# A decoder layer on eight cores: layer norm's last step with the deviation as a second tensor operand, and every engine's steps in a new order

## The chip, the cores and the metric

The kernel runs on one Trainium2 chip, on 8 cores, four to a die. Each core has its own matrix engine (TensorE, PE in the profile; its weight loads are PEld), VectorE (DVE), ScalarE (ACT), GpSimd (POOL) and SyncE (SP), which issues the DMAs here. The cores share nothing: each gets 4 of the 32 batch entries and all the weights. The metric is the device time in microseconds of the slowest core.

## The reference

One decoder layer in float32, with a layer norm behind each of its three parts. `x` is (32, 112, 256), the context (32, 375, 256); 16 heads of 16 channels.

```python
q = x @ Wq + bq
kv_latent = gelu(x @ Wkd + bkd); lat = kv_latent[..., :64] + kv_latent[..., 64:]
k, v = split(lat @ Wku + bku)                       # self-attention through a latent of 64
x = layernorm(x + softmax(causal(q k^T / 4)) v @ Wo + bo)

q = x @ Wq2 + bq2;  k, v = split(ctx @ Wkv + bkv)   # cross-attention, 375 keys
x = layernorm(x + softmax(q k^T / 4 - slope[h] * |distance|) v @ Wo2 + bo2)

probs = softmax(x @ router_w.T); top-2 of 8 experts # every expert is computed, two are kept
out = sum_k (x @ expert[k] + probs[k]) * weight[k]
x = layernorm(x + out)                              # (x - mean) / sqrt(var + 1e-5), no gain
```

## The kernel before

Each core works on its four batch entries `b` = 0 to 3, as one straight program per engine. An engine's program is a list of small steps, written out by hand as a tuple such as `(turned_self, 1, 3)`: the step's function and its arguments, the batch entry first. An engine runs its list strictly in order; between engines there are semaphores, and each step begins with the waits that it needs. So a step that waits holds up everything behind it in its list, even what is ready. A second table, `BANKS`, gives each TensorE product one of the eight PSUM banks; `take` (line 361) makes a step wait until the bank's previous content has been read out. Two strings, `TAKEN_SELF` and `TAKEN_CROSS`, say for each turned tile of probabilities whether ScalarE ("a") or VectorE ("v") copies it out of PSUM.

The way of one batch entry through self-attention: `latent`, `queries_self`, `keys_self` and `values_self` project (for entries 2 and 3 together, "unit" 2); `scores_self(b)` makes the products of all 16 heads into four banks; `max_self(b, r)` on VectorE moves one of them to SBUF with the causal mask and takes the row extremes; `lower_self` on GpSimd subtracts them; `exps_self` on ScalarE takes exponentials; `turned_self(b, r)` on TensorE transposes; `take_self` copies the result (ScalarE or VectorE); `weighted_self(b)` multiplies by the values. Then `out_self_turned`, `att_self`, `att_self_turned` and `out_self` normalise, turn and project. `residual_self` (line 927, VectorE) adds x and gathers mean and variance; GpSimd's `norm_self` (line 1130) takes the deviation's inverse `rstd` by a power (line 1127); VectorE's `norm_self` (line 936) calls `layernorm` (line 919) and writes `x1`. `x1_turned(b)` and `queries_cross(b)` lead into cross-attention. Its keys and values (`keys_cross(b, g)`, two steps; `values_cross(b, c)`, three) depend on the context alone and serve as filling anywhere earlier. Cross-attention runs in four quads `j` of four heads: `scores_cross`, `max_cross`, `exps_cross`, `turned_cross`, `take_cross`, `weighted_cross`. The experts follow (`x2_turned`, `router`, `experts_pair`), entry by entry, with the last products at the very end of TensorE's list.

Expert weights are used as a sum of two parts. `weights(k)`, k = 0 to 3, makes them for two experts: ScalarE rounds 128x1024 values to the first part (line 672), GpSimd subtracts this from the original for the second (line 1121). SyncE's list gives the order of the loads; `load_ctx(b)` for b of 2 and 3 waits until the buffer's keys and values have been computed, and what stands behind it in the list (`load_x(3)`, `stage_weights(1)` and so on) waits with it.

The layer norm's last step, as it is before, with `y`, `mv` (mean) and `rstd` all in SBUF and the two statistics as per-row scalars:

```python
return nc.vector.tensor_scalar(dst[:], y[:], mv[n - 1][:, 0:1], rstd[n - 1][:, 0:1],
                               ALU.subtract, ALU.mult)
```

In the order before, GpSimd has `(norm_self, 0), (weights, 0), (bias_x1, 0)` in a row; VectorE has `(residual_self, 0), (norm_self, 0), (max_self, 2, 0)`; TensorE has `(turned_self, 1, 3), (x1_turned, 0), (scores_self, 2)`.

Of the kernel before, what the change touches and what calls it, by code (L numbers as in the profile page):

```python
# [14 lines left out]
ALL_BATCH, T, C = 32, 112, 256  # L15
# [27 lines left out]
    ("atr_s", 0): 5, ("atr_s", 1): 2, ("atr_s", 2): 6, ("atr_s", 3): 7, ("atr_x", 0): 6, ("atr_x", 1): 2,  # L43
    ("atr_x", 2): 0, ("atr_x", 3): 6, ("ks", 0): 0, ("ks", 1): 1, ("ks", 2): 5, ("kx", 0, 0): 6, ("kx", 0, 1): 3,
    ("kx", 1, 0): 4, ("kx", 1, 1): 4, ("kx", 2, 0): 7, ("kx", 2, 1): 3, ("kx", 3, 0): 2, ("kx", 3, 1): 0,
    ("lat", 0): 0, ("lat", 1): 1, ("lat", 2): 6, ("logits", 0): 0, ("logits", 1): 7, ("logits", 2): 2,
    ("logits", 3): 7, ("moe", 0, 0): 3, ("moe", 0, 1): 3, ("moe", 0, 2): 3, ("moe", 0, 3): 1, ("moe", 1, 0): 3,
# [1245 lines left out]
```

How the kernel before makes its waits and increments, by code:

```python
        def since(eng, semaphore, n):  # L243
            if n > 0:
                eng.wait_ge(semaphore, n)
# [7 lines left out]
        def awaited(eng, constants):  # L254
            eng.wait_ge(loaded[constants], n_const[constants])
# [29 lines left out]
        @block.sync  # L286
# [43 lines left out]
            def stage_weights(k):  # L330
                if k == 0:
                    sp.wait_ge(s["lat_mm"], len(UNITS))
                    sp.wait_ge(s["qs_mm"], len(UNITS))
                since(sp, s["weights_lo"], k - 1)
                sp.dma_start(w_stage[k % 2][:], w_staged[k]).then_inc(staged[k % 2], 16)
# [7 lines left out]
            def store(b):  # L343
                sp.wait_ge(s["out_sb"], b + 1)
                sp.dma_start(out[b], y3[:]).then_inc(stored, 16)
            for step, *at in (
                (load_columns,), (load_xT, 0), (load_queries,), (load_keys,), (load_causal,), (load_xT, 1),
                (load_xT, 2), (load_values,), (load_eye,), (load_ctx, 0), (load_kv,), (load_outs,),
                (load_bias_rows,), (load_x, 0), (load_distance,), (load_ctx, 1), (load_x, 1), (load_x, 2),
                (stage_weights, 0), (load_ctx, 2), (load_x, 3), (stage_weights, 1), (load_ctx, 3),
                (stage_weights, 2), (stage_weights, 3), (store, 0), (store, 1), (store, 2), (store, 3),
            ):
                step(*at)
            sp.wait_ge(stored, nb * 16)
# [41 lines left out]
            def warm_up():  # L397
                pe.wait_ge(s["warm_set"], 1)
                ones = x1T[:].rearrange("p g t -> p (g t)").bitcast(BF16)
                for _ in range(WARM_UPS):
```

## Time and profile before

| | |
|---|---|
| median of 3 runs | 151.19 us (150.69 to 169.41) |
| the profiled execution | 150.49 us |
| its span, slowest of 8 cores | 148.7 us (146.7 to 148.7) |
| PE busy | 137.1 us, 92% |
| PEld busy | 106.6 us, 72% |
| DVE busy | 109.2 us, 73% |
| ACT busy | 94.8 us, 64% |
| POOL busy | 65.0 us, 44% |

The profiled execution's own time is the span of its slowest core and what lies around it (start and end of the program), 1.8 us here. An engine is busy while an instruction of its own runs; TensorE's matmuls overlap, so how long one step really takes TensorE is read from the start of one step to the start of the next. [...]

### The profile page before, as it was taken

To read this page: it belongs to the slowest core of one execution; us is meant where nothing else is said; L and a number is where in the kernel's file an instruction comes from. 1 tells how busy PE (TensorE), PEld (TensorE's weight loads), DVE (VectorE), ACT (ScalarE), POOL (GpSimd) and SP (SyncE) were. 2 spreads that over 40 slices of the span, in tenths; PEclk is the share of its full clock that TensorE was granted. 3 is DMA by queue.
4 is the path that set the end of the run, shared out by engine and by line. 5 is a ranking of instruction groups with operands and counts; after the bars stand their busy time and mean duration, and the time that the engine had idled before them with its cause. 6 is when DMAs were issued, how large, how long until landed. Compare 5 with 4: busy or idle time off the path is not lost.

```text
span 148.7 us, 4210 instructions; the slowest of 8 cores (146.7 to 148.7 us)
## 1 busy us (share of the span) xinstructions
PE 137.1 (92%) x1476; PEld 106.6 (72%) x1476; DVE 109.2 (73%) x457; ACT 94.8 (64%) x214; POOL 65.0 (44%) x93
## 2 busy tenths in 40 slices
PE   6897999959999999999999999999999999999920
PEld 2596887848567788778788878887887877777700
DVE  1059354446878789929886789989999777898992
ACT  3028949933589999998979488985788725102000
POOL 8408149766698599949064400004030111220401
PEclk9999999986999999999999999999999999999995
DMA  4899980000166131000000000000000001001011
GB/s 88 212 255 267 183 234 4 0 4 2 33 247 201 50 99 44 4 0 4 0 0 7 0 7 0 0 4 0 4 2 0 4 0 31 0 4 31 2 31 31
DMA packets 4020, 7.78 MB, mean 52 GB/s; under 512 B 576, under 2 KB 2480, under 8 KB 4000
## 3 DMA queue, kind: packets, MB, share of 16 engines
q1 hardware_dynamic: 4000, 7.51, 19.0%
q8 instruction: 12, 0.20, 0.5%
q14 instruction: 8, 0.07, 0.2%
HBM read 7.05 MB, written 0.46 MB: 51 GB/s over the span
## 4 chain that ended last, share of the span: by engine, by line
PE 79%; issue 9%; DMA 3%; DVE 3%; POOL 2%; SPq 1%; POOLq 0%; DVEq 0%
PE bank L386 24%; PE bank L555 15%; PE bank L568 8%; PE bank L544 8%; PE bank L393 7%; PE bank L470 4%; DMA wq<-in_w_queries_dram 3%; PE bank L458 3%; PE bank L481 3%; PE bank L374 2%; PE bank L380 2%; PE bank L447 2%; PE bank L438 1%; DVE acc L1035 1%; POOL rstd L1127 1%
## 5 line engine op out<-in xcount | busy, mean ns | idle before, releaser
L758 ACT ACTIVATE probs_x<-probs_x,nmax_x 112x375 f32<-112x375 f32 x64 | 35.4, 605 | 1.0 <-DVE nmax_x L948 0.9
L948 DVE CUSTOM_DVE_ANT_0 probs_x<-bank,distance_sb 112x375 f32<-112x375 f32 x64 | 31.8, 544 | 4.3 <-PE bank L544 3.8
L555 PE MATMUL bank<-eye_sb,probs_x 112*128 112x112 f32 (+1 forms) x192 | 27.8, 268 | 0.0
L1127 POOL TENSOR_TENSOR rstd<-veps,minus_half 112x1 f32<-112x1 f32 x12 | 6.6, 551 | 45.2 <-DVE veps L916 45.2
L675 ACT ACTIVATE probsT_x<-bank 128x448 f32<-128x448 f32 (+1 forms) x35 | 18.9, 544 | 11.5 <-PE bank L555 11.4
L555 PEld LDWEIGHTS bank<-eye_sb,probs_x 112*128 112x128 f32 (+1 forms) x192 | 22.0, 155 | 4.9 <-issue 3.0
L1144 POOL TENSOR_TENSOR probs_s<-probs_s,nmax_s 112x448 f32<-112x448 f32 x16 | 14.6, 933 | 12.3 <-DVE nmax_s L886 12.3
L886 DVE CUSTOM_DVE_ANT_0 probs_s<-bank,causal_sb 112x112 f32<-112x112 f32 x64 | 12.9, 269 | 6.8 <-PE bank L458 6.8
L393 PE MATMUL bank<-wexp_hi,x2T_lo 128*112 128x512 f32 x32 | 13.6, 424 | 0.0
L393 PE MATMUL bank<-wexp_lo,x2T_hi 128*112 128x512 f32 x32 | 12.6, 394 | 0.0
L386 PE MATMUL bank<-xwkv,ctxT 128*128 128x256 f32 (+1 forms) x48 | 12.6, 384 | 0.0
L568 PE MATMUL bank<-probsT_x,v_x 128*32 128x112 f32 (+1 forms) x384 | 12.6, 263 | 0.0
L393 PE MATMUL bank<-wexp_hi,x2T_hi 128*112 128x512 f32 x32 | 12.5, 392 | 0.0
L386 PE MATMUL bank<-ctxT,xwkv 128*128 128x375 f32 x32 | 11.6, 484 | 0.0
L568 PEld LDWEIGHTS bank<-probsT_x,v_x 128*32 128x32 f32 (+1 forms) x384 | 8.7, 110 | 2.8 <-issue 1.3
L1035 DVE SCALAR_TENSOR_TENSOR acc<-bank,coefficients,acc 112x256 f32<-112x256 f32 x20 | 8.8, 480 | 2.1 <-PE bank L393 2.0
L1121 POOL TENSOR_TENSOR wexp_lo<-w_stage,wexp_hi 128x1024 fp32r<-128x1024 f32 x4 | 9.5, 2368 | 2.0 <-ACT wexp_hi L672 2.0
L958 DVE COPY probsT_x<-bank 128x448 f32<-128x448 f32 (+1 forms) x13 | 8.1, 622 | 2.3 <-PE bank L555 2.0
L470 PE MATMUL bank<-eye_sb,probs_s 112*112 112x112 f32 x64 | 8.9, 261 | 1.0 <-issue 1.0
L470 PEld LDWEIGHTS bank<-eye_sb,probs_s 112*112 112x112 f32 x64 | 6.9, 133 | 3.2 <-issue 2.3
L710 ACT ACTIVATE probs_s<-probs_s 112x448 f32<-112x448 f32 x16 | 8.7, 571 | 0.0
L386 PEld LDWEIGHTS bank<-xwkv,ctxT 128*128 128x128 f32 (+1 forms) x48 | 8.1, 188 | 0.8 <-issue 0.2
(120 smaller groups left out, 280.4 us busy)
## 6 DMA issues: line engine op xcount, KB each, us to landing
w_stage<-in_w_staged_dram SPq DMA_DIRECT2D x4, 512.0 KB, 4.6
ctxT<-in_ctx_turned_dram SPq DMA_DIRECT2D x4, 375.0 KB, 5.2
w_outs_sb<-in_w_outs_dram SPq DMA_DIRECT2D x1, 768.0 KB, 9.3
xwkv<-in_w_kv_dram SPq DMA_DIRECT2D x1, 512.0 KB, 7.2
x_in<-in_x_dram SPq DMA_DIRECT2D x4, 112.0 KB, 11.4
out_dram<-y SPq DMA_DIRECT2D x4, 112.0 KB, 1.8
wq<-in_w_queries_dram SPq DMA_DIRECT2D x1, 256.0 KB, 5.1
wku<-in_w_keys_dram SPq DMA_DIRECT2D x2, 128.0 KB, 5.1
```

The costliest lines, as they stand in the source:

```text
L386: mm = pe.matmul(dst, lhsT(g), rhs(g), start=(g == 0), stop=(g == HALF - 1))
L393: mm = pe.matmul(dst, lhsT(l, g), rhs(r, g), start=(g == 0 and l == 1), stop=(g == HALF - 1 and l + r == 0))
L470: mm = pe.transpose(dst[0:T, j * T:(j + 1) * T], probs_s[r][:, j * T:(j + 1) * T], eye_f[0:T, 0:T])
L544: mm = pe.matmul(dst[r][0:T, 0:EVEN_KEYS], q_parts[b % 2][a][row:row + STRIP, head, m, :], k_parts[b % 2][c][row:row + STRIP, m, :], start ...
L555: mm = pe.transpose(dst[0:kn, r * T:(r + 1) * T], probs_x[quad % 3][:, r, k0:k0 + kn], eye_f[0:T, 0:T])
L568: mm = pe.matmul(held["ot", b][row:row + STRIP, j * T:(j + 1) * T], v_x[b % 2][0:kn, c, m * HEADS // 2 + 2 * r + head, :], probsT_x[quad % ...
L675: return nc.scalar.activation(dst, src, ACT.Copy)
L758: nc.scalar.activation(probs_x[quad % 3][:, r, :], probs_x[quad % 3][:, r, :], ACT.Exp, bias=nmax_x[:, quad % 3, r:r + 1], scale=-1.0).the ...
L886: last = nc.vector.tensor_tensor_reduce(out=probs_s[r][:, j * T:(j + 1) * T], in0=held["ss", b, r][0:T, j * T:(j + 1) * T], in1=causal_sb[ ...
L948: nc.vector.tensor_tensor_reduce(out=probs_x[quad % 3][:, r, :], in0=held["sx", b, j, r][0:T, 0:KEYS], in1=distance_sb[:], scale=-SLOPES[h ...
L1035: return nc.vector.scalar_tensor_tensor(out=dst[:], in0=src, scalar=coef[b % 2][:, e:e + 1], in1=before[:], op0=ALU.mult, op1=ALU.add)
L1144: nc.gpsimd.tensor_tensor(lowered, lowered, least, ALU.subtract).then_inc(s["lowered_s_sb"], 1)
```

## The change

Three things change; what is computed stays the same.

First, `layernorm` uses `scalar_tensor_tensor` with the mean as the per-row scalar and `rstd`, broadcast along the row, as a second tensor operand. It is called twelve times a core, for three norms of four batch entries.

Second, the lists of TensorE, ScalarE, VectorE and GpSimd stand in a new order (SyncE's is the same). TensorE's list holds the same 194 steps; the first 7 and the last 69 stand as before. The context's projections come earlier: `values_cross(0, ...)` ahead of and between the first turns, `keys_cross(0, 0)` and `keys_cross(0, 1)` around `weighted_self(0)`.

Third, `BANKS` is a new table throughout, and the two strings give VectorE 8 of the 16 copies of self-attention (5 before) and 15 of the 48 of cross-attention (13 before).

```diff
-TAKEN_SELF = "avaaaaaavaavvvaa"
-TAKEN_CROSS = "aaaaaaavaaavaavavavaaavaavvaavvaavavaavaaaaaaaaa"
+TAKEN_SELF = "vaavavavvaavaavv"
+TAKEN_CROSS = "vvaavvaaaaavavaaaavaavaavavaavvaavavaavaaaaaaaaa"
...
@@ TensorE's list
                 (latent, 0), (fill, 3), (queries_self, 0), (keys_self, 0), (queries_self, 1), (latent, 1),
-                (scores_self, 0), (values_self, 0), (keys_self, 1), (latent, 2), (queries_self, 2),
-                (turned_self, 0, 0), (keys_self, 2), (turned_self, 0, 1), (values_cross, 0, 0),
-                (turned_self, 0, 2), (values_cross, 0, 1), (turned_self, 0, 3), (scores_self, 1),
-                (weighted_self, 0), (values_cross, 0, 2), (out_self_turned, 0), (values_self, 1),
-                (keys_cross, 0, 0), (att_self_turned, 0), (values_self, 2), (turned_self, 1, 0),
-                (values_cross, 1, 0), (out_self, 0), (turned_self, 1, 1), (values_cross, 1, 1),
-                (turned_self, 1, 2), (values_cross, 1, 2), (turned_self, 1, 3), (x1_turned, 0), (scores_self, 2),
-                (weighted_self, 1), (values_self, 3), (queries_cross, 0), (out_self_turned, 1), (keys_cross, 0, 1),
...
+                (scores_self, 0), (keys_self, 1), (latent, 2), (values_self, 0), (queries_self, 2), (keys_self, 2),
+                (values_cross, 0, 0), (turned_self, 0, 0), (values_cross, 0, 1), (turned_self, 0, 1),
+                (values_cross, 0, 2), (turned_self, 0, 2), (keys_cross, 0, 0), (turned_self, 0, 3),
+                (scores_self, 1), (weighted_self, 0), (keys_cross, 0, 1), (out_self_turned, 0),
+                (values_cross, 1, 0), (turned_self, 1, 0), (values_self, 1), (att_self_turned, 0),
+                (turned_self, 1, 1), (values_cross, 1, 1), (out_self, 0), (turned_self, 1, 2),
+                (values_cross, 1, 2), (turned_self, 1, 3), (scores_self, 2), (weighted_self, 1), (x1_turned, 0),
+                (values_self, 2), (keys_cross, 1, 0), (out_self_turned, 1), (queries_cross, 0), (values_self, 3),
...
@@ ScalarE's list
-                (latent, 0), (keys_self, 0), (latent, 1), (values_self, 0), (keys_self, 1), (latent, 2),
-                (exps_self, 0, 0), (exps_self, 0, 1), (exps_self, 0, 2), (take_self, 0, 0), (keys_self, 2),
...
+                (latent, 0), (keys_self, 0), (latent, 1), (keys_self, 1), (latent, 2), (values_self, 0),
+                (exps_self, 0, 0), (exps_self, 0, 1), (keys_self, 2), (values_cross, 0, 0), (exps_self, 0, 2),
...
+                (exps_self, 1, 2), (values_cross, 1, 1), (exps_self, 1, 3), (weights, 0), (take_self, 1, 2),
+                (values_cross, 1, 2), (weights, 1), (out_self, 1), (x1_turned, 0), (values_self, 2),
...
             def layernorm(n, dst, y, b):
                 dve.wait_ge(s[f"rstd{n}"], b + 1)
-                return nc.vector.tensor_scalar(dst[:], y[:], mv[n - 1][:, 0:1], rstd[n - 1][:, 0:1],
-                                               ALU.subtract, ALU.mult)
+                return nc.vector.scalar_tensor_tensor(out=dst[:], in0=y[:], scalar=mv[n - 1][:, 0:1],
+                                                      in1=rstd[n - 1][:, 0:1].broadcast_to([T, C]),
+                                                      op0=ALU.subtract, op1=ALU.mult)
...
@@ VectorE's list
-                (max_self, 0, 3), (queries_self, 2), (take_self, 0, 1), (max_self, 1, 0), (max_self, 1, 1),
-                (max_self, 1, 2), (att_self, 0), (max_self, 1, 3), (residual_self, 0), (norm_self, 0),
...
+                (max_self, 0, 3), (queries_self, 2), (take_self, 0, 0), (take_self, 0, 3), (max_self, 1, 0),
+                (max_self, 1, 1), (max_self, 1, 2), (max_self, 1, 3), (att_self, 0), (take_self, 1, 1),
+                (residual_self, 0), (take_self, 1, 3), (norm_self, 0), (max_self, 2, 0), (max_self, 2, 1),
...
@@ GpSimd's list
-                (bias_x, 2), (keys_parts, 0, 0), (norm_self, 0), (weights, 0), (bias_x1, 0), (lower_self, 2, 0),
...
+                (lower_self, 1, 2), (lower_self, 1, 3), (keys_parts, 0, 1), (bias_x, 3), (norm_self, 0),
+                (weights, 0), (bias_x1, 0), (lower_self, 2, 0), (lower_self, 2, 1), (lower_self, 2, 2),
...
```

## Rows read from the trace of the kernel before

**Rows 1.** Cores: span from first to last instruction, mean granted TensorE clock.

```profile
core 0: 147.5 us, clock 0.989
...
core 3: 148.7 us, clock 0.976
core 4: 148.6 us, clock 0.977
core 5: 146.7 us, clock 0.988
```

**Rows 2.** Windows, core 3: length, then busy us by engine, clock, DMA, GB/s.

```profile
29.80:32.00 2.20, 0.58 (x5) 0.20 (x2) 1.73 (x1) 0.78 (x2) 1.97 (x2) 1.00 0.00 0
32.00:35.90 3.90, 3.78 (x67) 3.16 (x67) 2.23 (x23) 0.81 (x2) 1.61 (x3) 0.56 0.02 4
35.90:60.00 24.10, 24.06 (x256) 17.69 (x254) 19.64 (x98) 21.29 (x46) 20.03 (x22) 1.00 0.33 104
60.00:142.00 82.00, 81.95 (x923) 64.22 (x922) 69.16 (x251) 53.70 (x127) 23.83 (x41) 1.00 0.02 6
```

**Rows 3.** Timeline, core 3, first gap: start, us, engine, line, what, idle before.

```profile
12.38 1.68 PE L386 MATMUL bank<-xT,wq 128*128 128x224 f32 x8
...
13.04 1.28 ACT L710 ACT_TABLE_LOAD   x1
...
14.34 1.51 ACT L710 ACTIVATE probs_s<-probs_s 112x448 f32<-112x448 f32 x3
...
15.01 0.56 PE L470 MATMUL bank<-eye_sb,probs_s 112*112 112x112 f32 x4 [0.96 <-issue]
```

**Rows 4.** Timeline, core 3, second gap, from `out_self(0)` to `queries_cross(0)`.

```profile
26.07 1.03 PE L386 MATMUL bank<-w_outs_sb,attT_s 128*112 128x256 f32 x4
26.93 0.55 PE L470 MATMUL bank<-eye_sb,probs_s 112*112 112x112 f32 x4
...
29.03 2.35 POOL L1121 TENSOR_TENSOR wexp_lo<-w_stage,wexp_hi 128x1024 fp32r<-128x1024 f32 x1
29.10 2.43 DVE L921 TENSOR_SCALAR x<-y,mv,rstd 112x256 f32<-112x256 f32 x1 [0.68 <-POOL rstd L1127]
...
29.45 0.55 PE L470 MATMUL bank<-eye_sb,probs_s 112*112 112x112 f32 x4
...
31.63 0.38 PE L374 MATMUL bank<-eye_sb,x 112*128 112x112 f32 x2 [1.62 <-issue]
...
36.09 1.04 PE L386 MATMUL bank<-x1T,w_outs_sb 128*128 128x112 f32 x8
```

**Rows 5.** Timeline, core 0, TensorE: `x1_turned(0)` and `queries_cross(0)`.

```profile
31.93 0.38 PE L374 MATMUL bank<-eye_sb,x 112*128 112x112 f32 x2 [1.62 <-issue]
...
34.84 1.04 PE L386 MATMUL bank<-x1T,w_outs_sb 128*128 128x112 f32 x8
```

**Rows 6.** Line 921, core 3: count, duration ns min/median/max, first and last start.

```profile
L921 DVE TENSOR_SCALAR x<-y,mv,rstd x8: 407/409/2427, 29.1 to 133.8; 112x256 f32<-112x256 f32 x8
```

**Rows 7.** Groups of instructions, core 3: count, busy us, mean ns, idle before.

```profile
L895 DVE COPY probsT_s<-bank 112x448 f32<-112x448 f32 x5 | 3.0, 618 | 1.4 <-PE bank L470 1.4
...
L1042 DVE SCALAR_TENSOR_TENSOR acc<-acc,shift 112x256 f32<-112x256 f32 x4 | 1.9, 478 | 0.1
```

**Rows 8.** Timeline, core 3, TensorE alone: steps whose starts give their lengths.

```profile
15.42 0.94 PE L438 MATMUL bank<-latT,wku 128*128 128x224 f32 x4
16.19 0.55 PE L470 MATMUL bank<-eye_sb,probs_s 112*112 112x112 f32 x4
16.57 1.04 PE L386 MATMUL bank<-xwkv,ctxT 128*128 128x256 f32 x4
17.45 0.55 PE L470 MATMUL bank<-eye_sb,probs_s 112*112 112x112 f32 x4
...
19.20 1.05 PE L458 MATMUL bank<-k_s,q_s 32*112 32x112 f32 x32
20.18 0.97 PE L481 MATMUL bank<-probsT_s,v_s 112*32 112x112 f32 x32
21.08 1.12 PE L386 MATMUL bank<-xwkv,ctxT 128*119 128x256 f32 x4
```

More of the change, by code:

```diff
@@ L42 @@
 BANKS = {
[L43 to L47, printed above, removed]
@@ L623, in _ @@
-                (turned_self, 2, 1), (keys_cross, 1, 1), (scores_cross, 0, 1), (turned_self, 2, 2),
-                (turned_cross, 0, 0, 0), (turned_self, 2, 3), (turned_cross, 0, 0, 1), (keys_cross, 2, 0),
-                (scores_self, 3), (weighted_self, 2), (turned_cross, 0, 0, 2), (x1_turned, 1), (keys_cross, 2, 1),
-                (scores_cross, 0, 2), (out_self_turned, 2), (turned_self, 3, 0), (queries_cross, 1),
-                (turned_cross, 0, 1, 0), (att_self_turned, 2), (weighted_cross, 0, 0), (turned_cross, 0, 1, 1),
@@ L628, in _ @@
-                (turned_self, 3, 1), (scores_cross, 0, 3), (turned_self, 3, 2), (turned_cross, 0, 1, 2),
-                (out_self, 2), (turned_self, 3, 3), (turned_cross, 0, 2, 0), (scores_cross, 1, 0),
-                (weighted_cross, 0, 1), (weighted_self, 3), (keys_cross, 3, 0), (x1_turned, 2),
-                (turned_cross, 0, 2, 1), (keys_cross, 3, 1), (queries_cross, 2), (turned_cross, 0, 2, 2),
-                (scores_cross, 1, 1), (turned_cross, 0, 3, 0), (out_self_turned, 3), (turned_cross, 0, 3, 1),
@@ new lines, in _ @@
+                (scores_cross, 0, 0), (turned_self, 2, 2), (keys_cross, 2, 0), (scores_cross, 0, 1),
+                (turned_self, 2, 3), (x1_turned, 1), (keys_cross, 2, 1), (scores_self, 3), (weighted_self, 2),
+                (queries_cross, 1), (turned_cross, 0, 0, 0), (turned_cross, 0, 0, 1), (out_self_turned, 2),
+                (turned_self, 3, 0), (turned_cross, 0, 0, 2), (turned_self, 3, 1), (turned_cross, 0, 1, 0),
+                (scores_cross, 0, 2), (turned_cross, 0, 1, 1), (att_self_turned, 2), (turned_self, 3, 2),
@@ new lines, in _ @@
+                (weighted_cross, 0, 0), (turned_cross, 0, 1, 2), (out_self, 2), (scores_cross, 0, 3),
+                (weighted_cross, 0, 1), (turned_cross, 0, 2, 0), (turned_self, 3, 3), (turned_cross, 0, 2, 1),
+                (turned_cross, 0, 2, 2), (keys_cross, 3, 0), (x1_turned, 2), (scores_cross, 1, 0),
+                (weighted_self, 3), (queries_cross, 2), (scores_cross, 1, 1), (turned_cross, 0, 3, 0),
+                (out_self_turned, 3), (turned_cross, 0, 3, 1), (keys_cross, 3, 1), (att_self_turned, 3),
@@ L798, in _ @@
-                (exps_self, 1, 3), (keys_cross, 0, 0), (values_cross, 1, 0), (weights, 0), (take_self, 1, 1),
-                (values_cross, 1, 1), (take_self, 1, 2), (values_cross, 1, 2), (take_self, 1, 3), (x1_turned, 0),
-                (out_self, 1), (values_self, 3), (exps_self, 2, 0), (exps_self, 2, 1), (exps_self, 2, 2),
-                (keys_cross, 0, 1), (att_self_turned, 1), (keys_cross, 1, 0), (exps_self, 2, 3),
-                (exps_cross, 0, 0, 0), (exps_cross, 0, 0, 1), (exps_cross, 0, 0, 2), (exps_cross, 0, 0, 3),
@@ new lines, in _ @@
+                (exps_self, 0, 3), (values_cross, 0, 1), (take_self, 0, 1), (values_cross, 0, 2),
+                (take_self, 0, 2), (keys_cross, 0, 0), (out_self, 0), (exps_self, 1, 0), (keys_cross, 0, 1),
+                (exps_self, 1, 1), (take_self, 1, 0), (values_cross, 1, 0), (att_self_turned, 0), (values_self, 1),
+                (exps_self, 1, 2), (values_cross, 1, 1), (exps_self, 1, 3), (weights, 0), (take_self, 1, 2),
+                (values_cross, 1, 2), (weights, 1), (out_self, 1), (x1_turned, 0), (values_self, 2),
@@ new lines, in _ @@
+                (keys_cross, 1, 0), (exps_self, 2, 0), (exps_self, 2, 1), (att_self_turned, 1), (values_self, 3),
+                (exps_self, 2, 2), (keys_cross, 1, 1), (take_self, 2, 1), (exps_self, 2, 3), (take_self, 2, 2),
+                (exps_cross, 0, 0, 0), (exps_cross, 0, 0, 1), (keys_cross, 2, 0), (exps_cross, 0, 0, 2),
+                (exps_cross, 0, 0, 3), (x1_turned, 1), (exps_cross, 0, 1, 0), (exps_cross, 0, 1, 1),
+                (keys_cross, 2, 1), (exps_cross, 0, 1, 2), (exps_cross, 0, 1, 3), (weights, 2), (out_self, 2),
@@ L837, in _ @@
+                (router, 3),
             ):
```

201 lines of the change are left out of this document (99 added, 102 removed), and 62 rows, old and new, of the table BANKS.

## The prediction

> **What bounds the kernel now.** I read the cores first. The slowest, core 3, took 148.7 us from first to last instruction, core 4 took 148.6, and the six others 146.7 (core 5) to 147.5 (core 0); the two slow ones also have the lower mean TensorE clock [rows 1]. So something costs about 1.5 us on two cores and not on the rest. The sum below is made against this profiled execution, which took 150.49 us, 1.8 more than its longest span; the median of the runs shown is 151.19 and the fastest 150.69, so my number stands 0.2 to 0.7 us on the low side of such figures.
>
> Next the windows of core 3. From 35.9 to 60 us TensorE is busy 24.06 of 24.10 us, and from 60 to 142 us 81.95 of 82.00 [rows 2]. There is nothing to win there but TensorE work, and the change removes none. The two windows ahead of it are different: 0.58 us busy of 2.20, and then 3.90 us at a mean granted clock of 0.56, that is mostly at 1.2 GHz in place of 2.4. VectorE in 35.9 to 60 us is busy 19.64 of 24.10, so it has 4.46 us to spare there. After 142 us TensorE has nothing left.
>
> Then the timeline, gap by gap. **The first gap** is 0.96 us, ahead of the first turn of the self-attention's exponentials at 15.01: ScalarE loads its table from 13.04 and starts the exponentials at 14.34, and TensorE, done with `queries_self(2)`, has that turn as its next step [rows 3]. **The second gap** lies at 29.83 to 31.63. `turned_self(1, 3)` starts at 29.45; a step of this kind takes 0.38 us, from start to start [rows 8], so TensorE could go on at 29.83, but its next step, `x1_turned(0)`, starts at 31.63: 1.80 us lost. What it waits for is the layer norm's last step on VectorE, TENSOR_SCALAR at 29.10, which took 2.43 us [rows 4] where the same instruction has a median of 0.41 [rows 6]. It did not compute for 2.43 us: GpSimd's subtraction of `weights(0)` (line 1121) started 0.07 us before it and took 2.35, and VectorE ended 0.15 us after that [rows 4]. VectorE was held by GpSimd for 2.02 us. **The half clock** comes right behind: from `x1_turned(0)` to `queries_cross(0)` core 3 needs 31.63 to 36.09, 4.46 us [rows 4]; core 0, with the same gap but its clock at full, needs 31.93 to 34.84, 2.91 us [rows 5]. The difference, 1.55 us, is what sets cores 3 and 4 apart.
>
> **The change, part by part.**
>
> *The new instruction.* SCALAR_TENSOR_TENSOR over 112x256 with all operands in SBUF took 0.478 us, against 0.41 for the old one [rows 6, 7]: 0.07 us more, twelve times. Ten of the twelve lie beside TensorE work. The last two, of the last batch's cross-attention and of the output, stand where TensorE or the end waits for them: +0.14 us. Whether GpSimd holds the new form too, no row tells: the trace has no long VectorE instruction with two tensor operands in SBUF beside a long one of GpSimd. So the price of a hold is bounded by 0 and by the 2.02 us above. I take 0, as the nearest row of that form (line 1042) shows no hold, and keep the other end as the first rival.
>
> The Trainium skill, "SBUF — State Buffer", section "Who interferes with whom", says that a Vector instruction in a two-port mode, and also one with two SBUF inputs, contends with a GpSimd instruction that reads SBUF, and that the later of the two blocks until the first is done. By that rule the new form is no better than the old one, and the time would be that of the first rival below. The trace agrees for the old form (2.43 us beside 0.41); no run here shows the new one.
>
> *The first gap.* The new TensorE order puts `keys_self(2)` and `values_cross(0, 0)` between `queries_self(2)` and the first turn: 0.77 and 0.88 us from start to start [rows 8], 1.65 of work over a wait of 0.96. ScalarE's list up to the first exponentials holds the same six steps, with `values_self(0)` moved from fourth to last; TensorE delivers that one before ScalarE is through with the others, so the turn is no later than now. Price: -0.96 us. The cover needs the context and its weights at about 14.8, 1.7 us ahead of the 16.57 at which they are first used now, without a wait [rows 8]; if they have not landed by then, at most the 0.96 us stays.
>
> *The second gap.* Let s be the start of `out_self(0)`, now 26.07 [rows 4]. The norm can start at s + 3.03 (29.10), and without a hold x1 is there at s + 3.44. From the start of `out_self(0)` to `x1_turned(0)` TensorE now has `out_self(0)` itself 0.86, a turn 0.38, values 0.88, a turn 0.38, `scores_self(2)` 0.98, `weighted_self(1)` 0.90 [rows 4, 8]: s + 4.38. VectorE now has the copy `take_self(1, 3)` (0.62 [rows 7]) ahead of the norm; it waits for the second of these turns, which is over at s + 0.86 + 0.38 + 0.88 + 0.55 = s + 2.67, so the norm starts at s + 3.3 (2.67 + 0.62) and x1 is there at s + 3.8. That is 0.6 us before TensorE asks. Behind the norm in VectorE's list stand the four `max_self(2, ...)`, whose scores end at s + 3.5, so they lose at most 0.3 us. Price: -1.80 us. With no gap I expect no half clock: -1.55 us on the slowest core.
>
> *All else in new order.* The 194 TensorE steps are the same, and so is the number of changes between the small-tile steps (scores, weighted values) and full-array steps (32 each way), the last 69 steps stand in the old order, and so does the end of every other queue that matters. SyncE's list is unchanged, but what releases it moves: `load_ctx(2)` and `stage_weights(1)` wait for `keys_cross(0, 1)`, which is now right behind `weighted_self(0)`; they come earlier, never later. The copies out of PSUM that VectorE takes rise from 18 to 23: six more up to the first entry's cross-attention, nearly all ahead of 60 us, and one fewer later. Six at 0.62 us are 3.7 us, into its 4.46 us to spare [rows 2, 7]. Each can make TensorE wait briefly, as its queue is in order. The bounds for all such short waits are 0 (TensorE's 0.04 us in the 24.10 now) and 0.96, the one wait for a chain of this kind that the trace has. Nothing says which is nearer: I take the middle, +0.5 us, and keep both.
>
> **Sum:** -0.96 - 1.80 - 1.55 + 0.14 + 0.5 = -3.67; 150.49 - 3.67 = **146.8 us**.
>
> **The rivals.**
>
> *The new form is held too* (the edit changes nothing about the hold). GpSimd's list keeps `weights(0)` right behind its part of the norm, so its subtraction again starts just ahead of VectorE, at s + 2.96. Now the norm ended 2.50 us after that start; with 0.07 more x1 comes at s + 5.53. TensorE asks at s + 4.38: a gap of 1.2 us in place of 1.80. For it: the queues stand as they did, and TENSOR_SCALAR was held. Against it: the hold is shown for that instruction alone, and GpSimd must have its operand by then, which ScalarE's half of `weights(0)` delivers only some tenths before; if that is late, VectorE goes first. Time: 148.0, and 149.5 where the gap brings the half clock back on some core.
>
> *VectorE becomes the bound* between 15 and 60 us. If the six copies meet none of its spare time, TensorE waits 3.7 us more; if this comes in two pieces as long as the gap that now precedes the half clock, each brings 1.55: 146.8 + 3.7 + 3.1 = 153.6, slower than now. It decides at 3.7 us of added waits and half clock together. For it: 81% busy now, and a shorter stretch to fit into. Against it: 4.46 us spare are more than 3.7.
>
> **How the numbers follow.** Forecast 0.46 (145.5 to 147.9), new form held 0.40 (0.25 without half clock, 0.15 with), VectorE the bound 0.09, the remaining 0.05 spread near no change. The low end takes the short waits at 0 and gives back the 0.8 us by which undisturbed cores differ anyhow (146.7 to 147.5 [rows 1]); the high end is the held case with half clock, with 0.2 us for the runs' median. Range 145.5 to 149.7. A measurement of this kernel can tell 2% from no change, about 3.0 us; faster than that means under 148.2. The forecast case is (0.44), and half of the held case without half clock (0.13): faster 0.57, same 0.37, slower 0.06.
>
> **What would show it.** Right: no row of TensorE idle between 12 and 40 us above 0.5 us; the granted clock 1.0 in every window before the tail on all cores, which then agree to within 1 us; all layer norm instructions at 0.48 us; the end of the last expert product 3.5 to 4.5 us earlier. Held form: one of the twelve at about 2.5 us next to line 1121. VectorE bound: TensorE's window from 32 to 56 us with several waits released by VectorE's copies. I am wrong if the gap at x1 stays with an unheld norm, or if TensorE is no longer full between 40 and 95 us, where I have only the sums of the present order to go by.

## The result, and the profile after

The changed kernel takes 149.63 us, median of 6 runs (149.57 to 150.33); the kernel before took 151.44 in the same comparison. The ratio is 0.991, 95% interval 0.988 to 0.994: faster, but by less than 1%, which at a limit of 2% counts as no change, where I had forecast 146.8. The 151.44 is the median of six runs with the one of 169.41 among them, which belongs to a slower state and which the ratio leaves out. The profiled execution took 149.65 us against 150.49.

The cores come first again. Line by line against [rows 1]:

```profile
core 0: 147.1 us, clock 0.993
...
core 3: 147.4 us, clock 0.989
core 4: 147.3 us, clock 0.990
core 5: 147.9 us, clock 0.991
```

Cores 3 and 4 no longer stand apart, and no core has the low mean clock. But the six cores that had not been disturbed before (146.7 to 147.5) now take 147.1 to 147.9. Only the two slow cores have won.

The windows of core 3, the columns as in [rows 2], the last one ending at 140 us:

```profile
29.80:32.00 2.20, 2.08 (x67) 1.61 (x64) 1.97 (x2) 1.11 (x2) 2.20 (x2) 1.00 0.08 32
32.00:35.90 3.90, 2.81 (x13) 1.63 (x14) 3.90 (x32) 1.83 (x5) 3.49 (x5) 1.00 0.00 0
35.90:60.00 24.10, 23.82 (x282) 18.16 (x281) 21.84 (x96) 20.49 (x44) 21.53 (x22) 1.00 0.21 63
60.00:140.00 80.00, 79.65 (x887) 61.83 (x886) 67.33 (x245) 52.22 (x124) 19.27 (x36) 1.00 0.02 5
```

The first number behind each length is TensorE. The clock stays at 1.00 (it was 0.56 in the second window). The idle time has not gone: 1.09 us are missing in the second window, 0.28 in the third, 0.35 in the fourth, where 0.04 and 0.05 were missing before. VectorE (third number) went from 19.64 to 21.84 of 24.10.

The first gap, core 0, TensorE alone: `queries_self(2)`, `keys_self(2)`, `values_cross(0, 0)` and the first turn follow each other without a break, where [rows 3] had 0.96 us idle.

```profile
12.33 1.68 PE L386 MATMUL bank<-xT,wq 128*128 128x224 f32 x8
13.84 0.92 PE L438 MATMUL bank<-latT,wku 128*128 128x224 f32 x4
14.60 1.03 PE L386 MATMUL bank<-xwkv,ctxT 128*128 128x256 f32 x4
15.46 0.55 PE L470 MATMUL bank<-eye_sb,probs_s 112*112 112x112 f32 x4
```

The second gap, core 0, all engines; it answers [rows 4]:

```profile
29.66 0.62 DVE L894 COPY probsT_s<-bank 112x448 f32<-112x448 f32 x1 [0.35 <-PE bank L470]
...
29.92 2.37 POOL L1122 TENSOR_TENSOR wexp_lo<-w_stage,wexp_hi 128x1024 fp32r<-128x1024 f32 x1
...
30.20 2.37 DVE L920 SCALAR_TENSOR_TENSOR x<-y,mv,rstd 112x256 f32<-112x256 f32 x1
...
30.54 0.97 PE L481 MATMUL bank<-probsT_s,v_s 112*32 112x112 f32 x32
...
32.67 0.38 PE L374 MATMUL bank<-eye_sb,x 112*128 112x112 f32 x2 [1.16 <-issue]
```

The new form is held as the old one was: 2.37 us, ending 0.28 us after GpSimd's subtraction. The copy out of PSUM at 29.66 overlaps the same subtraction and takes its usual 0.62. `weighted_self(1)` takes 0.91 from start to start where nothing waits behind it (e3 below), so TensorE could go on at 31.45 and starts `x1_turned(0)` at 32.67: 1.22 us lost, where it was 1.80 before. Of line 920's instructions one is long, as of line 921's in [rows 6]:

```profile
L920 DVE SCALAR_TENSOR_TENSOR x<-y,mv,rstd x8: 475/485/2370, 30.2 to 131.6; 112x256 f32<-112x256 f32 x8
```

Two things are new. TensorE waits shortly in five places between 33 and 65 us; the largest, core 0 (`queries_cross(2)`'s read-out on VectorE, and the turn that waits for its bank):

```profile
62.88 1.30 DVE L871 TENSOR_SCALAR q_x<-bank,columns_sb 128x112 f32<-128x112 f32 x4
...
63.47 0.60 PE L555 MATMUL bank<-eye_sb,probs_x 112*128 112x112 f32 x4
...
64.33 0.51 PE L380 MATMUL bank<-eye_sb,o_s 128*112 128x128 f32 x3 [0.26 <-DVE q_x L871]
```

`turned_cross(0, 3, 0)` takes 0.38 and `out_self_turned(3)` starts 0.86 after it. And near the end VectorE stops where the profile shows nothing that it waits for. Core 0, VectorE alone, first the kernel after, then the same two instructions of the kernel before:

```profile
134.99 0.17 DVE L995 CAST idxf<-idx 112x2 f32<-112x2 uint32 x1
135.44 0.48 DVE L1035 SCALAR_TENSOR_TENSOR acc<-bank,coefficients,acc 112x256 f32<-112x256 f32 x1 [0.28 <-issue]
```

```profile
135.88 0.17 DVE L995 CAST idxf<-idx 112x2 f32<-112x2 uint32 x1
135.96 0.48 DVE L1035 SCALAR_TENSOR_TENSOR acc<-bank,coefficients,acc 112x256 f32<-112x256 f32 x1
```

From start to start 0.45 us in place of 0.08, on all 8 cores.

**A measure that is steadier than the span.** On the cores of these profiles `scores_self(0)` starts anywhere from 8.7 to 11.3 us, because the loads ahead of it land at different times (core 0 of e4 waits 1.64 us for one and starts at 11.18). So I compare two lengths: the **stretch** from the start of `scores_self(0)` to the end of TensorE's last product, and the **tail** from there to the end of the span. For core 0 of the changed kernel the rows of TensorE are

```profile
9.60 1.05 PE L458 MATMUL bank<-k_s,q_s 32*112 32x112 f32 x31
...
139.46 0.39 PE L393 MATMUL bank<-wexp_hi,x2T_hi 128*112 128x512 f32 x1
```

which gives 139.85 - 9.60 = 130.25. In most of the kernels the eight cores agree within about 0.1 us; apart from the half clock, the cores of before spread over 0.28, and one core of e7 is 1.07 longer. Medians over the cores, in us:

| kernel | median | before in its comparison | ratio, 95% interval | stretch | tail |
|---|---|---|---|---|---|
| before | | 150.4 to 151.4 | | 130.67 (cores 3, 4: 132.35, 132.08) | 6.71 |
| after | 149.63 | 151.44 | 0.991 (0.988 to 0.994) | 130.24 | 7.22 |
| e1_old_form | 149.19 | 150.62 | 0.990 (0.987 to 0.993) | 130.04 | 7.06 |
| e2_form_alone | 150.96 | 150.62 | 1.003 (1.000 to 1.005) | 130.75 (three cores 132.3 to 132.6) | 6.85 |
| e3_after_swap | 148.13 | 150.62 | 0.984 (0.980 to 0.987) | 128.65 | 7.21 |
| e4_before_swap | 147.72 | 150.62 | 0.980 (0.976 to 0.983) | 128.70 | 6.69 |
| e5_shift | 148.68 | 150.57 | 0.989 (0.984 to 0.993) | 130.22 | 6.85 |
| e6_banks | 148.81 | 150.57 | 0.990 (0.986 to 0.993) | 129.74 | 7.22 |
| e7_all_three | 147.67 | 150.57 | 0.981 (0.977 to 0.986) | 128.55 | 6.85 |
| e8_before_fill | 147.41 | 150.57 | 0.979 (0.975 to 0.984) | 128.68 | 6.70 |
| e9_att_first | 147.63 | 150.75 | 0.982 (0.978 to 0.987) | 128.72 | 6.85 |
| e10_att_old_form | 147.23 | 150.75 | 0.977 (0.973 to 0.981) | 128.44 | 6.70 |
| e11_halves | 149.69 | 150.75 | 0.994 (0.992 to 0.997) | 130.64 | 7.21 |
| e12_copy_back | 147.19 | 150.49 | 0.977 (0.973 to 0.981) | 128.48 | 6.85 |
| e13_second_hold | 147.77 | 150.38 | 0.982 (0.978 to 0.986) | 128.87 | 6.85 |
| e14_second_hold_old | 147.43 | 150.38 | 0.979 (0.976 to 0.982) | 128.68 | 6.71 |

On the undisturbed cores stretch and tail together went from 137.4 to 137.45: nothing. On core 3 they went from 139.03 to 137.4, the 1.6 us of the half clock. That is the whole gain. The other runs agree: of the 536 cores in 67 runs of the kernel before, 200 had a mean clock of 0.975 to 0.980, as cores 3 and 4 in [rows 1], and the rest 0.985 to 0.994; of the 48 in the six runs of the changed kernel none was below 0.982.

### The profile page after: what moved, and what is told of

Read it like the earlier page. It is cut to its first block, busy times and chain, and to the rows that moved or that the text cites. A ratio compares the mean times of both kernels' runs of the same rounds, so it can differ in the third digit from the quotient of the medians.

```text
span 147.9 us, 4213 instructions; the slowest of 8 cores (147.1 to 147.9 us)
## 1 busy us (share of the span) xinstructions
PE 136.3 (92%) x1476; PEld 105.3 (71%) x1476; DVE 112.7 (76%) x462; ACT 92.8 (63%) x209; POOL 65.0 (44%) x93
## 4 chain that ended last, share of the span: by engine, by line
PE 73%; issue 10%; DVE 7%; DMA 4%; POOL 2%; SPq 1%; POOLq 0%; DVEq 0%
PE bank L386 23%; PE bank L555 14%; PE bank L568 8%; PE bank L393 7%; PE bank L544 7%; DMA xT<-in_x_turned_dram 4%; PE bank L470 4%; PE bank L458 3%; PE bank L374 2%; PE bank L380 2%; PE bank L481 2%; DVE probs_s L885 2%; DVE q_x L871 1%; PE bank L447 1%; SPq L289 1%
## 5 line engine op out<-in xcount | busy, mean ns | idle before, releaser
L675 ACT ACTIVATE probsT_x<-bank 128x448 f32<-128x448 f32 (+1 forms) x33 | 17.7, 544 | 11.1 <-PE bank L555 10.7
L958 DVE COPY probsT_x<-bank 128x448 f32<-128x448 f32 (+1 forms) x15 | 9.2, 622 | 1.4 <-PE bank L555 1.2
L894 DVE COPY probsT_s<-bank 112x448 f32<-112x448 f32 x8 | 5.0, 620 | 5.9 <-PE bank L470 5.9
L854 DVE SCALAR_TENSOR_TENSOR q_s<-bank,columns_sb 128x224 f32<-128x224 f32 (+1 forms) x6 | 2.9, 524 | 8.0 <-PE bank L386 8.0
```

The lines of the kernel that those rows point to most:

```text
L675: return nc.scalar.activation(dst, src, ACT.Copy)
```

## The experiments

### Is it the form or the place that is held?

e1 puts the old instruction into the new order, e2 the new one into the old order (the diff is the one of `layernorm`, undone or alone).

> The changed kernel's new order with the old TENSOR_SCALAR in the layer norm. Theory A (the hold belongs to the place, GpSimd's subtraction of weights(0) just ahead, and takes either form): the first of the twelve again takes 2.3 to 2.4 us, TensorE again waits 1.1 to 1.2 us ahead of x1_turned(0), and only the end gets shorter, by 2 x 0.07 = 0.14 us and up to 0.2 with what is queued behind: 149.4 to 149.6 where the changed kernel took 149.6. Theory B (the old form escapes in the new order, or the new form is what costs): that norm takes 0.41, the gap goes, and the time falls by about 1.1 to 148.5.

> The kernel before with the new SCALAR_TENSOR_TENSOR alone, every order and bank as before. Theory A (the new form is held like the old one): the first norm takes 2.4 to 2.5 us next to line 1121, the gap ahead of x1_turned(0) stays at 1.8 us (the end of the hold is set by GpSimd), cores with the half clock behind it are still there, and the time is that of before plus about 0.15 from the last two norms: ratio 1.000 to 1.002. Theory B (the new form is free of the hold, and what held it in the changed kernel was something of the new order): norm 0.48, gap under 0.2, half clock gone, 148 to 149.

Line 920 of e1 (core 0), then line 921 of e2 (core 0):

```profile
L920 DVE TENSOR_SCALAR x<-y,mv,rstd x8: 403/410/2296, 29.6 to 130.8; 112x256 f32<-112x256 f32 x8
```

```profile
L921 DVE SCALAR_TENSOR_TENSOR x<-y,mv,rstd x8: 476/481/2559, 28.5 to 131.8; 112x256 f32<-112x256 f32 x8
```

Theory A holds in both. Either form is held in either order, and nothing of the hold hangs on the edit. In e2 three cores fell to the half clock again, with the gap that [rows 4] shows:

```profile
core 2: 148.9 us, clock 0.978
core 3: 149.1 us, clock 0.976
...
core 7: 148.2 us, clock 0.979
```

What the new form costs was too small in both expectations. With the old form the changed kernel is 0.36 us shorter, 0.20 in the stretch and 0.16 in the tail. Of the 0.20, 0.13 come at `x1_turned(0)`: the held norm ends 0.28 us after GpSimd's instruction with the new form (after, e2) and 0.15 after it with the old one (before, e1). The other 0.07 come ahead of `x2_turned(3)`, at the norm that TensorE waits for there. As a ratio e2 is 1.0025 (1.0004 to 1.0047).

### Is the hold the whole second gap?

e3 and e4 exchange two steps in GpSimd's list, in the new and in the old kernel:

```diff
-(weights, 0), (bias_x1, 0), (lower_self, 2, 0)
+(bias_x1, 0), (weights, 0), (lower_self, 2, 0)
```

> The changed kernel with one exchange in GpSimd's list: bias_x1(0) ahead of weights(0). bias_x1(0) waits for x1, so that the long subtraction can only start when the first norm is done. Theory A (the 1.05 to 1.2 us ahead of x1_turned(0) are the hold and nothing else): the first norm takes 0.48, x1_turned(0) follows weighted_self(1) without a wait, max_self(2) comes 2 us earlier and with it the two short waits at 33 to 35 us (0.17 and 0.19) go; TensorE's end comes 1.0 to 1.4 us earlier and the time is 148.2 to 148.7. Theory B (another wait stands close behind the hold): the gap shrinks but the end of TensorE's last product moves by under 0.5 us; named as suspects are GpSimd's lower_self(2, .) that now start 0.4 later.

> The kernel before with the same exchange in GpSimd's list (bias_x1(0) ahead of weights(0)), old form and old order. Theory A: the first norm takes 0.41, x1 comes 2.0 us earlier, the gap of 1.80 us ahead of x1_turned(0) shrinks to under 0.2, no core shows the half clock behind it: undisturbed cores 1.6 to 1.8 us shorter, cores 3 and 4 by 3.2; time about 148.0 (from 151.2 to 151.4), which would be faster than the changed kernel with two lines of order. Theory B (TensorE needs the new order to use an earlier x1, something else is late next): the gap shrinks to 0.5 to 1.2 us and the time lies between 149 and 150.5.

Timeline of e4, core 0:

```profile
30.62 0.41 DVE L921 TENSOR_SCALAR x<-y,mv,rstd 112x256 f32<-112x256 f32 x1 [0.68 <-POOL rstd L1127]
30.96 0.55 PE L470 MATMUL bank<-eye_sb,probs_s 112*112 112x112 f32 x4
31.11 0.73 POOL L1173 TENSOR_TENSOR x_in<-x,bias_rows_sb 112x256 f32<-112x256 f32 x1 [0.53 <-DVE x L921]
31.35 0.35 PE L374 MATMUL bank<-eye_sb,x 112*128 112x112 f32 x2
...
31.79 2.37 POOL L1121 TENSOR_TENSOR wexp_lo<-w_stage,wexp_hi 128x1024 fp32r<-128x1024 f32 x1
```

In e4 the norm takes 0.41, and the turn of x1 follows `turned_self(1, 3)` 0.39 later, without a wait. `bias_x1(0)` needs x1, so the long subtraction can only come behind the norm. The same place in e3, core 0:

```profile
30.47 0.48 DVE L920 SCALAR_TENSOR_TENSOR x<-y,mv,rstd 112x256 f32<-112x256 f32 x1
...
30.80 0.97 PE L481 MATMUL bank<-probsT_s,v_s 112*32 112x112 f32 x32
...
31.71 0.41 PE L374 MATMUL bank<-eye_sb,x 112*128 112x112 f32 x2
```

Theory A in both kernels: the stretch falls by 1.97 us in e4 and by 1.59 in e3 (the gap's 1.22 and the two short waits behind it), and no core of e4 shows the half clock. **With the hold gone the two kernels have equally long stretches**, 128.65 and 128.70, and e3's tail is 0.52 longer. New order and new form together, the filled first gap included, are worth nothing net. As the form costs the stretch 0.19 to 0.28 where nothing holds it long (e10 and e14 below), the order alone gains some 0.2 us, by estimate. Two entries of one list, exchanged in the kernel before, do 2% where the change did 0.9%.

### VectorE's stop near the end

In the changed kernel the stop sits between the same two records of VectorE's sequence on every core. e5 puts instructions ahead of everything:

```diff
+            for k in range(7):
+                nc.vector.memset(spare[:, k:k + 1], 0.0)
             awaited(dve, "columns")
```

> The changed kernel with seven tiny memsets of a spare tile at the head of VectorE's program, where it is idle for 6 us; everything behind them is 7 instructions later in its queue. In the changed kernel VectorE stands still for 0.28 us in front of the weighted sum at 135.4 us, with no semaphore open, at the same place of its instruction sequence (between the 571st and the 572nd record) on all 8 cores, and on none of the kernel before, which has five instructions fewer. Theory A (the stop belongs to a position in the instruction stream, so that adding instructions moves it): the stop at this weighted sum goes, it lands seven instructions earlier, where VectorE waits for the router's logits anyway; the time from the last TensorE product to the end falls from 7.2 to 6.8 us, the rest is unchanged: 149.2 to 149.3. Theory B (the stop belongs to this instruction and its neighbours on the other engines): 7.2 us stay.

The same place in e5 (core 0, VectorE; the lines are three further down):

```profile
135.03 0.17 DVE L998 CAST idxf<-idx 112x2 f32<-112x2 uint32 x1
135.11 0.48 DVE L1038 SCALAR_TENSOR_TENSOR acc<-bank,coefficients,acc 112x256 f32<-112x256 f32 x1
```

Theory A: the stop is gone, the tail falls from 7.22 to 6.85, the stretch stays (130.22). The 0.14 that remain over the tail of before are the new form's (e10 and e14 get back 0.15 and 0.14), two norms' worth. So seven more instructions save 0.37 us. e1, e3, e6 and e11, with the same number of VectorE instructions as the changed kernel, have the stop too; e7, e9, e10 and e12 to e14, with the memsets, do not, nor has the kernel before. That the stop is the fetching of instructions is argued, not shown: the profile's table of DMA queues has two instruction queues with 20 packets in the run, and the stop went with the count of instructions. The Trainium skill, "Runtime: NRT & Kernel Launch", section "Instruction fetch mechanics", says that an engine's instructions are fetched in blocks while it runs, and that the cost of crossing a block's end is mostly hidden. If the stop is of that kind, 0.37 us of it were not hidden here, at a place where VectorE had nothing else to wait for.

### The short waits: banks, order or load?

Each of four waits (0.17 and 0.30 us at 33 to 35, 0.30 at 52, 0.47 at 64) starts a step 0.14 us after VectorE had emptied the bank it was given. The second I had put at 0.19, too small: the step ahead of it takes 1.56 us from start to start here and 1.26 in e3 and e6. e6 gives those steps other banks, e7 adds the exchange and the memsets.

```diff
-("tx", 0, 1, 1): 3   ("otr_s", 3): 0   ("tx", 0, 3, 1): 6   ("kx", 1, 0): 2   ("otr_s", 1): 6
+("tx", 0, 1, 1): 2   ("otr_s", 3): 6   ("tx", 0, 3, 1): 0   ("kx", 1, 0): 4   ("otr_s", 1): 0
```

> The changed kernel with five entries of the PSUM bank table changed, no order: turned_cross(0,1,1) from bank 3 to 2, out_self_turned(3) from 0 to 6, turned_cross(0,3,1) from 6 to 0, keys_cross(1,0) from 2 to 4, out_self_turned(1) from 6 to 0. Theory A (four of TensorE's short waits, 0.17 and 0.19 at 33 to 35 us, 0.30 at 52 and 0.47 at 64, are waits for a bank that VectorE had not emptied, since each starts 0.14 us after its bank came free): all four go and the last TensorE product ends 0.9 to 1.1 us earlier; 148.5 to 148.8. Theory B (VectorE is the bound there, the banks only show it): the waits go over to the next steps that need VectorE's results, the end moves by under 0.4 us.

> The changed kernel with GpSimd's exchange (bias_x1(0) ahead of weights(0)), the five bank entries and the seven memsets together. If the hold, the bank waits and the stop at the end are three separate costs, their savings add: 1.4 us (hold), 0.8 (the two bank waits that the exchange leaves), 0.4 (the stop): against the exchange alone 1.1 to 1.2 us less, 146.9 to 147.2 where the kernel before has 150.6 to 151.4. If VectorE is the bound behind them, less than half of the 1.2 is seen, 147.6 to 148.1.

TensorE in e6, core 0:

```profile
51.14 0.60 PE L555 MATMUL bank<-eye_sb,probs_x 112*128 112x112 f32 x4
52.06 0.38 PE L374 MATMUL bank<-eye_sb,att_s 112*128 112x112 f32 x2 [0.32 <-DVE att_s L905]
```

All four waits went, some 1.2 us, and 0.30 and 0.35 came in their place, at `att_self_turned(2)` and `att_self_turned(3)`: the next steps that need something of VectorE. The stretch fell by 0.50, between the theories. In e7 the two bank waits that the exchange had left went as well, 0.77, and 0.65 came back; 0.10 of the stretch stayed. The tail kept its 0.37, so that together less than half of the hoped-for 1.2 was seen. So the banks only showed that VectorE is late there. e9 and e10 change VectorE's order on top of e7, e12 its load (with eight memsets, as VectorE has one copy fewer):

```diff
 e9, e10   -(queries_cross, 1), (att_self, 2)            +(att_self, 2), (queries_cross, 1)
           -(max_cross, 1, 1, 1), (att_self, 3)          +(att_self, 3), (max_cross, 1, 1, 1)
 e10       layernorm as before the change (TENSOR_SCALAR)
 e12       TAKEN_CROSS "vvaa..." -> "vaaa...": ScalarE has (take_cross, 0, 0, 1) between two exponentials
```

> The kernel with the exchange, the bank entries and the seven memsets, and two moves in VectorE's list: att_self(2) ahead of queries_cross(1), and att_self(3) one step earlier, ahead of max_cross(1,1,1). There, att_self_turned(2) waited 0.54 us and att_self_turned(3) 0.35 for VectorE's att_s. Theory A (VectorE's order costs this, not its load): both waits go, and the stretch from scores_self(0) to TensorE's last product falls from 128.55 to about 127.7 us; the time by 0.8. Theory B (VectorE is full there, whatever is put first makes the next one late): the stretch stays within 0.3 us of 128.55, the waits being found at scores_cross(1,0) or at the turns that follow.

> The same with the layer norm's TENSOR_SCALAR in place of SCALAR_TENSOR_TENSOR: what the new form costs where nothing holds it. Theory A (0.07 us twelve times, of which only the last few are on the path to the end): 0.15 to 0.4 us less than with the new form. Theory B (the form is free): no difference within 0.1 us in the stretch from scores_self(0) to the end. By theory A of the moves and of the form together 146.5 to 146.9, the shortest of all.

> The kernel with the exchange, the bank entries and the memsets (eight now, so that the length of VectorE's program stays), with one of the copies that the change gave to VectorE handed back to ScalarE: turned_cross(0,0,1)'s, 0.57 us ahead of att_self(2), placed between two of ScalarE's exponentials where it idles 0.27 us. Theory A (VectorE's load, the copies moved to it, is what makes TensorE wait for att_s at 50 us): the 0.54 us ahead of att_self_turned(2) shrink to under 0.1, and the stretch from scores_self(0) to TensorE's last product falls from 128.55 to 128.0 to 128.2. Theory B (ScalarE is as full there, so that the copy costs as much where it goes): the stretch stays within 0.2 of 128.55, with new waits for ScalarE's turns or exponentials.

e9: theory B, 128.72. The wait at `att_self_turned(2)` went, the one at `att_self_turned(3)` stayed, 0.24 appeared at `weighted_cross(0, 0)` and 0.36 at `x1_turned(2)`. e10: the old form saves 0.28 in the stretch and 0.15 in the tail, 0.43 in all, a little more than theory A's 0.4; but the time, 147.23, misses the 146.5 to 146.9 that rested on the moves as well. e12: the 0.54 went as hoped, 0.33 came at `x1_turned(2)`, and the stretch gained 0.08. That is theory B in size; the wait's new place is neither theory's. There the trace of e12 (core 0) has this:

```profile
56.79 0.98 POOL L1156 TENSOR_TENSOR k_x_lo<-k_x,k_x_hi 128x376 fp32r<-128x376 f32 x1
...
56.90 1.16 DVE L923 SCALAR_TENSOR_TENSOR x<-y,mv,rstd 112x256 f32<-112x256 f32 x1
```

A second hold: the third layer norm, behind a 0.98 us subtraction of `keys_parts(2, 0)`. e13 treats it as e3 did the first, and e14 is e13 with the old form.

```diff
-(keys_parts, 2, 0), (bias_x1, 2), (keys_parts, 2, 1)
+(bias_x1, 2), (keys_parts, 2, 0), (keys_parts, 2, 1)
```

> The kernel with the copy handed back, and in GpSimd's list bias_x1(2) ahead of keys_parts(2,0), as bias_x1(0) was put ahead of weights(0). Theory A (the third layer norm, 1.16 us beside GpSimd's k_x subtraction, is a second hold): it takes 0.48, the 0.33 us ahead of x1_turned(2) go, and the stretch from scores_self(0) to TensorE's last product falls from 128.47 to 128.1 or 128.2. Theory B (VectorE's load): the norm is short, but the wait stays or turns up at queries_cross(2) or att_self_turned(3), and the stretch stays within 0.1 us.

> The same with the layer norm's TENSOR_SCALAR. Theory A (the new form costs 0.07 us a time where VectorE is late, plus the last two): 0.2 to 0.35 us less than with the new form, in the stretch and behind it together; the shortest kernel of all, about 146.6 to 146.9. Theory B: no difference over 0.1 us.

Timeline of e13, core 0:

```profile
56.51 0.48 DVE L923 SCALAR_TENSOR_TENSOR x<-y,mv,rstd 112x256 f32<-112x256 f32 x1
...
57.07 0.73 POOL L1177 TENSOR_TENSOR x_in<-x,bias_rows_sb 112x256 f32<-112x256 f32 x1 [1.18 <-DVE x L923]
...
58.32 1.00 POOL L1156 TENSOR_TENSOR k_x_lo<-k_x,k_x_hi 128x376 fp32r<-128x376 f32 x1
...
59.36 0.57 ACT L741 ACTIVATE k_x<-bank,columns_sb 128x375 f32<-128x375 f32 x1 [1.08 <-POOL k_x_lo L1156]
...
60.08 1.12 PE L387 MATMUL bank<-x1T,w_outs_sb 128*128 128x112 f32 x8 [0.72 <-ACT k_x L741]
```

The hold was real, the norm is back to 0.48; but the stretch is 0.39 longer. GpSimd stood still for 1.18 us until x1 came, the parts of the keys came later, ScalarE's copy of the next keys had to wait for them to be read, and TensorE waited 0.72 us for that copy's bank. The exchange was free at `weights(0)`, whose result nobody needs before the experts, and dear at `keys_parts(2, 0)`. In e14 the old form again saves 0.2 in the stretch and 0.14 in the tail, but with e13's loss in it the kernel is not the shortest.

### Does the first gap's term stand alone?

e8 takes e4 and moves only the fillers, each one place up (and gives three products other banks, so that they can move):

```diff
-(turned_self, 0, 0), (keys_self, 2), (turned_self, 0, 1), (values_cross, 0, 0), (turned_self, 0, 2), ...
+(keys_self, 2), (turned_self, 0, 0), (values_cross, 0, 0), (turned_self, 0, 1), (values_cross, 0, 1), ...
-(weighted_self, 0), (values_cross, 0, 2), (out_self_turned, 0)
+(weighted_self, 0), (out_self_turned, 0)
```

> The kernel before with GpSimd's exchange and, in TensorE's list, each filler step of the first turns moved up by one place (keys_self(2) ahead of turned_self(0,0), values_cross(0,0) to (0,2) each one turn earlier), with three bank entries to allow it. It tests the first gap's term alone. Theory A (0.94 us of idle TensorE at 13.5 us become work, and nothing behind waits): 0.77 to 0.94 us less than with the exchange alone, about 146.9. Theory B (the turns wait for ScalarE's exponentials one by one, so the work taken out from between them leaves gaps there): under 0.4 us less.

TensorE in e8, core 0:

```profile
14.35 0.57 PE L470 MATMUL bank<-eye_sb,probs_s 112*112 112x112 f32 x4 [0.20 <-issue]
...
19.62 0.97 PE L481 MATMUL bank<-probsT_s,v_s 112*32 112x112 f32 x32
21.35 0.40 PE L380 MATMUL bank<-eye_sb,o_s 128*112 128x128 f32 x2 [0.76 <-ACT o_s L675]
```

The stretch is 128.68, with e4's 128.70. The idle time ahead of the first turn shrank from 0.96 to 0.20 us, and the rest came back ahead of `out_self_turned(0)`, 0.76, where a filler used to cover ScalarE's copy of the weighted values. Theory B in its size, though the gap opened behind the turns and not between them.

### Does the hold end with GpSimd's instruction?

e11 writes the changed kernel's subtraction as two of half the size.

> The changed kernel with GpSimd's subtraction of a weights block written as two instructions of half the size, nothing else. Theory A (VectorE is held until the GpSimd instruction that was running when it came has ended, not until GpSimd is through): the first norm starts beside the first half, takes 1.2 to 1.3 us in place of 2.37 and runs when that half ends; the gap ahead of x1_turned(0) falls from 1.05-1.2 to under 0.2 us, and the stretch from scores_self(0) to TensorE's last product from 130.24 to about 129.0. Theory B (two halves back to back hold it like one): norm 2.4 us and the gap as it was, 130.2.

Timeline of e11, core 0:

```profile
30.10 2.51 POOL L1123 TENSOR_TENSOR wexp_lo<-w_stage,wexp_hi 128x512 fp32r<-128x512 f32 x2
...
30.38 2.50 DVE L920 SCALAR_TENSOR_TENSOR x<-y,mv,rstd 112x256 f32<-112x256 f32 x1
```

Theory B: VectorE came 0.28 us into the first half and was let go 0.27 us after the second. Back to back, two hold like one, and the split only costs (stretch 130.64).

## Why the prediction was wrong, point by point

| term | forecast | measured | from |
|---|---|---|---|
| first gap | -0.96 | -1.12 in its place, nothing net alone | `queries_self(2)` to the next step, 2.63 to 1.51, after; e8 |
| second gap | -1.80 | -0.58 (1.80 to 1.22) | after, core 0 |
| half clock | -1.55 | -1.4 to -1.7 | stretches of cores 4 and 3 against 130.67 |
| new form at the end | +0.14 | +0.36, with 0.13 of the second gap's 1.22 in it | e1 |
| short waits | +0.5 (0 to 0.96) | +1.48 (0.17, 0.30, 0.30, 0.24, 0.47) | after, core 0 |
| VectorE's stop | not in it | +0.37 | e5 |

The measured lengths run from start to start; the forecast 0.96 was the idle time that the profile prints, which is a little shorter. With the half clock at its middle, and the 0.13 counted once, the measured terms add to -1.2. The stretch and tail of the slowest cores went from 139.03 to 137.47, -1.6: 0.28 more were won in `x1_turned(0)` itself, which took 0.50 us from start to start on core 3 and now takes 0.22, and the rest in steps too small to list. Of the 1.6, 0.76 were lost again because `scores_self(0)` of the slowest core started at 10.43 in place of 9.67, which leaves the 0.8 between the spans, 148.7 and 147.9.

**The price of a hold of the new form, taken at 0,** was the first step to fail. I took it by line 1042 [rows 7], as the nearest row of that form. That row has no long GpSimd instruction beside it, so it could say nothing on the question; the other bound that I had set, 2.02, was near (2.37 less 0.48 is 1.89). The rule that I had put beside it, from the Trainium skill, "SBUF — State Buffer", section "Who interferes with whom", is what happened: two SBUF inputs contend as the two-port mode does. The Trainium skill also says there that, with at most one SBUF input and outside the two-port modes, a Vector instruction does not contend with GpSimd. The trace agrees: VectorE's read-outs of PSUM that started within a later subtraction kept their times, 0.27 and four of 0.33 (the four at 62.88, with no GpSimd instruction beside them, take the same). Timeline of the changed kernel, core 0:

```profile
49.92 2.38 POOL L1122 TENSOR_TENSOR wexp_lo<-w_stage,wexp_hi 128x1024 fp32r<-128x1024 f32 x1
...
50.33 0.27 DVE L885 CUSTOM_DVE_ANT_0 probs_s<-bank,causal_sb 112x112 f32<-112x112 f32 x1
...
50.53 1.30 DVE L871 TENSOR_SCALAR q_x<-bank,columns_sb 128x112 f32<-128x112 f32 x4
```

The first rival's gap, forecast at 1.2 us, was 1.22 on core 0. The half clock that it allowed for did not come: after a gap of this size no core of the changed kernel fell to 1.2 GHz, where after 1.8 us two (before) and after 1.9 us three (e2) of the eight in a profile did.

**The first rival's time,** 148.0, missed as well, by 1.6 us. The other three terms make it up: short waits 1.0 more than forecast, the stop 0.37, the form 0.2. That 149.63 lies inside the range, just under its end of 149.7, is luck: that end stood for the held form with the half clock, which did not come.

**The short waits** were mis-sized because I took the spare time of one window, 4.46 us, as if the six copies could use any of it. VectorE's list is in order, so what counts is the spare time ahead of each result that TensorE wants. Between 45 and 55 us it was busy 8.36 of 10 us before and 9.49 in the changed kernel (core 0), and with the hold gone it has almost no time left. This is the window of e7, core 0, VectorE the third number after the length:

```profile
45.00:55.00 10.00, 9.67 (x146) 7.92 (x141) 9.93 (x51) 9.01 (x18) 9.92 (x9) 1.00 0.17 56
```

The upper bound of 0.96 was one wait of one chain, and there were five places. This is the second rival's mechanism, at less than half of its price (3.7).

**The first gap's** step was right in place, and the loads landed in time on all cores of the changed kernel. In e7's profile one core did wait 0.8 us there for the cross-attention's weights, so the condition that I named is real. What it missed: moved fillers leave holes where they were, as e8 shows. In the changed kernel those holes were filled by yet earlier projections; that the price then appeared later, at VectorE, is my reading, which fits e3 but is not shown by a run of its own.

**The half clock** went as forecast, on all cores, but not for the reason that I gave: I had expected no gap, and the gap stayed at 1.22.

**The new form:** I named the cross-attention's last norm as being on the path and gave it its own 0.07 us, which TensorE lost there. Not counted were the 0.13 by which the held norm ends later, and that the tail lost 0.14 to 0.16, two norms' worth, where I had counted one.

Of the marks set down for right or wrong: the clock at 1.0 and cores within 1 us were met (147.1 to 147.9); no idle over 0.5 us, all norms at 0.48 and a last product 3.5 us earlier were not (core 3's came 1.8 us earlier). The sign of the held form, one norm at about 2.5 us next to GpSimd's subtraction, was there. So was the warning that TensorE might no longer be full between 40 and 95 us: 0.47 us at 64.

## What to carry to other kernels

Before an instruction is rewritten to escape a stall, find in the trace who it stalls behind, and ask whether that other instruction can simply come later: here one exchange in GpSimd's list, whose result was not needed for 70 us, beat the whole re-ordering, while the same exchange at a step with near consumers lost. A row may price a cost only if the suspected partner runs beside it. And a filled gap is a gain only if the work was not covering another wait; measure it from one fixed step to another, since start times differ more between cores than the change is worth.
